# Half of a subtraction moved from the vector engine to GpSimd in a two-layer graph attention kernel

**Profiler page.** The page is one execution under the profiler, slowest core; times in us unless marked ns, Lnnn a source line. Parts: engine busy times, 40 slices in busy tenths (PEclk is TensorE's granted clock), DMA queues, the critical chain, the costliest instruction groups (busy, mean ns, idle before and its releaser), DMA issues.

```text
span 2078.0 us, 49359 instructions
## 1 busy us (share of the span) xinstructions
PE 1964.9 (95%) x16000; PEld 1882.2 (91%) x16000; DVE 1732.0 (83%) x2883; ACT 1387.1 (67%) x3313; POOL 649.8 (31%) x1164
## 2 busy tenths in 40 slices
PE   5799999999999999998999989999999999999997
PEld 3798999989999899998999989999899998999987
DVE  2677889878898788987889878898888977899997
ACT  4765757667576775767757686576866668566754
POOL 4340524415143240523406233051332414234000
PEclk9899999999999999999999999999999999999999
DMA  4736401173011830127210371114701156000100
GB/s 108 159 60 132 93 2 47 47 163 72 2 50 45 175 61 17 41 56 172 47 32 27 68 173 32 33 32 83 170 16 38 37 100 155 2 22 11 42 21 31
DMA packets 76893, 138.89 MB, mean 67 GB/s; under 512 B 5952, under 2 KB 55872, under 8 KB 76608
## 3 DMA queue, kind: packets, MB, share of 16 engines
q0 software_dynamic: 18432, 67.12, 18.7%
q1 hardware_dynamic: 58176, 68.30, 10.3%
HBM read 185.60 MB, written 16.91 MB: 97 GB/s over the span
## 4 chain that ended last, share of the span: by engine, by line
PE 73%; DVE 9%; DMA 9%; issue 6%; ACT 2%; POOL 2%; DVEq 0%; SPq 0%; POOLq 0%; ACTq 0%
PE acc L819 19%; PE acc L821 18%; PE acc L820 18%; PE ps_w L781 10%; DMA adj_in<-in_adj 8%; PE ps_a L757 5%; DVE g_lo L420 4%; DVE g_full L405 3%; PE ps_h L769 2%; POOL rstd L371 1%; ACT g_hi L662 1%; DMA x_in<-in_x 1%; PE acc L781 0%; PE ps_h L802 0%; POOL vareps L369 0%
## 5 line engine op out<-in xcount | busy, mean ns | idle before, releaser
L819 PE MATMUL acc<-v_hi,g_hi 128*128 128x258 f32 x4096 | 1223.4, 299 | 36.1 <-DVE g_lo L420 23.1
L821 PE MATMUL acc<-v_hi,g_lo 128*128 128x258 f32 x4096 | 1165.1, 284 | 0.0
L820 PE MATMUL acc<-v_lo,g_hi 128*128 128x258 f32 x4096 | 1163.3, 284 | 0.0
L662 ACT ACTIVATE g_hi<-g_full 128x1024 fp32r<-128x1024 f32 x512 | 542.1, 1059 | 538.5 <-PE acc L821 484.6
L819 PEld LDWEIGHTS acc<-v_hi,g_hi 128*128 128x128 f32 x4096 | 782.3, 191 | 52.4 <-DVE g_lo L420 30.2
L420 DVE TENSOR_TENSOR g_lo<-g_full,g_hi 128x1024 fp32r<-128x1024 f32 x512 | 625.5, 1222 | 195.7 <-ACT g_hi L662 188.4
L820 PEld LDWEIGHTS acc<-v_lo,g_hi 128*128 128x128 f32 x4096 | 783.1, 191 | 2.2
L405 DVE SCALAR_TENSOR_TENSOR g_full<-beta_b,r_col,adj_t 128x512 f32<-128x512 f32 x1024 | 738.4, 743 | 51.8 <-DMA beta_b<-beta_rows 15.6
L821 PEld LDWEIGHTS acc<-v_hi,g_lo 128*128 128x128 f32 x4096 | 780.5, 191 | 0.0
L369 POOL TENSOR_TENSOR vareps<-moment,eps 128x1 f32<-128x1 f32 x256 | 126.4, 494 | 774.8 <-DVE moment L438 773.0
L781 PE MATMUL ps_w<-wcat,hcol 128*128 128x258 f32 x960 | 250.4, 383 | 0.0
(11 more groups left out here) (65 smaller groups left out, 1382.6 us busy)
## 6 DMA issues: line engine op xcount, KB each, us to landing
adj_in<-in_adj POOLq DMA_DIRECT2D x128, 512.0 KB, 5.3
x_in<-in_x SPq DMA_DIRECT2D x128, 128.0 KB, 2.1
xres<-in_x SPq DMA_DIRECT2D x32, 512.0 KB, 6.2
out_x<-xres SPq DMA_DIRECT2D x32, 512.0 KB, 3.4
beta_b<-beta_rows SPq DMA_DIRECT2D x16, 768.0 KB, 5.1
beta_b<-beta_rows SPq DMA_DIRECT2D x16, 256.0 KB, 4.5
wcat<-in_L_gnn_W SPq DMA_DIRECT2D x2, 256.0 KB, 8.3
g_full<-in_L_gnn_a SPq DMA_DIRECT2D x2, 256.0 KB, 8.6
```

Source lines behind the costliest of these rows:

```text
L662: nc.scalar.activation(g_hi[:, s % GS, :, :], g_full[:, s % GS, :, :], ACT.Copy).then_inc(g_hi_made, 1)
L819: nc.tensor.matmul(acc[t][:, 0:FW], hi, v_hi[:, kt, :], start=(kt == 0), stop=False)
L820: nc.tensor.matmul(acc[t][:, 0:FW], hi, v_lo[:, kt, :], start=False, stop=False)
L821: ins = nc.tensor.matmul(acc[t][:, 0:FW], lo, v_hi[:, kt, :], start=False, stop=(kt == T - 1))
```

**Starting point.**

| what | value |
|---|---|
| time, median of three | 2078.99 us |
| the profiled execution, its span | 2078.0 us |
| TensorE matmul busy | 1964.9 us, 95% |
| vector engine busy | 1732.0 us, 83%, 2883 instructions |
| ScalarE busy | 1387.1 us, 67% |
| GpSimd busy | 649.8 us, 31%, 1164 instructions |
| granted TensorE clock | 9 tenths or more in 39 of 40 slices, 8 in one |
| adjacency load, issue to landing | 5.3 us median, 128 loads |

**Computes.**

```python
def layer(x, adj, W, a1, a2):               # N = 2048, F = 256, eight graphs
    h  = maximum(layernorm(x), 0)
    Wh = h @ W
    e  = leaky_relu((Wh @ a1)[:, :, None] + (Wh @ a2)[:, None, :], 0.2)
    e  = where(adj == 0, -large, e)
    return softmax(e, axis=-1) @ Wh
x = x + layer(x, adj, ...)                  # layer 0
x = x + elu(layer(x, adj, ...))             # layer 1
```

**Change tried.** The subtraction of step s was one vector instruction over both source tiles (128x1024). Now the vector engine subtracts the first source tile (128x512) and GpSimd the second one (128x512), each with a semaphore. TensorE waits for the first ahead of the first source tile's matmuls and for the second ahead of the second's. In GpSimd's program the subtraction stands first in each step, ahead of the adjacency load and of the norm's four instructions; it waits for the rounding and for the matmuls of the step two before. The vector engine waits for GpSimd's semaphore too before it writes `g_full` again.

```diff
+        g_lo_odd_made = sem("g_lo_odd_made")
...
+            def edge_rest_odd(ph, s):
+                k = STEPS * ph.p + s
+                pool.wait_ge(g_hi_made, k + 1)
+                wait(pool, pair_done, k - GS + 1)
+                nc.gpsimd.tensor_tensor(g_lo[:, s % GS, 1, :], g_full[:, s % GS, 1, :],
+                                        g_hi[:, s % GS, 1, :].bitcast(F32), ALU.subtract).then_inc(g_lo_odd_made, 1)
+
             def phase(ph):
                 for s in range(STEPS):
+                    edge_rest_odd(ph, s)
                     for graph, t in adj_jobs(ph, s):
                         adj_load(graph, t)
...
                     wait(dve, g_lo_made, STEPS * ph.p + NQ * c + m - GS + 1)
+                    wait(dve, g_lo_odd_made, STEPS * ph.p + NQ * c + m - GS + 1)
...
-                nc.vector.tensor_tensor(g_lo[:, s % GS, :, :], g_full[:, s % GS, :, :],
-                                        g_hi[:, s % GS, :, :].bitcast(F32), ALU.subtract).then_inc(g_lo_made, 1)
+                nc.vector.tensor_tensor(g_lo[:, s % GS, 0, :], g_full[:, s % GS, 0, :],
+                                        g_hi[:, s % GS, 0, :].bitcast(F32), ALU.subtract).then_inc(g_lo_made, 1)
...
+                pe.wait_ge(g_lo_odd_made if i else g_lo_made, STEPS * ph.p + s + 1)
                 if i == 0:
-                    pe.wait_ge(g_lo_made, STEPS * ph.p + s + 1)
```

**Predicted.** The prediction took TensorE to bound the kernel, with the vector engine becoming the limit after the change. It summed 2079 - 23 (waits returned) + 70 (later loads) + 70 (contention) to about 2195 us, range 2085 to 2310 in 8 of 10 cases.

**After the run.** New time over old: 1.109, so slower.

The changed kernel takes 2307.15 us (median of four runs, 2298.13 to 2310.88), the kernel before 2078.89 us in the same comparison: 1.109 times as long, 95% interval 1.106 to 1.112. The profiled execution took 2298.13 us, with a span of 2296.4 us.

The account below looks back on a forecast made before the run.

Parts of the forecast that it names:

- TensorE bounds the kernel, and 23 us of its waits on the vector engine's subtraction come back: TensorE, busy 95% of the span, sets the time; of the halved subtraction's saving only 23.1 us of its waits can return directly.
- Loads go out 1.5 to 2 us later, half of it shows: +70 us: GpSimd's adjacency loads, behind rounding and subtraction, go out later; with two buffers about half shows: 112 loads times 0.6 us.
- GpSimd's 512 columns cost 0.6 to 2.2 us, say 1.4: GpSimd's half of the subtraction, priced at 1.4 us from the 539 ns it took for 128 columns.
- The engines hold each other, and the vector engine becomes the limit: +70 us: GpSimd's subtraction and vector instructions delay each other, so the vector engine's step exceeds the mean step: about +70 us.
- the step of 4.17 us: The vector engine's time per step: 3.38 us busy, minus 0.61 given away, plus 1.4 held out, against a mean of 4.06.

**Why the prediction was right in its direction, and where its terms missed.**

The forecast was 2195 us, 2085 to 2310, slower; 2307 us was measured, in the range by only 3 us and 112 us above the likeliest time. The main cause of the loss is that GpSimd's adjacency loads lost their lead, because the subtraction that waits for ScalarE's rounding was put ahead of them in GpSimd's program. With the load moved back ahead of the subtraction, and nothing else changed, the kernel took 2178.8 us, 128 us less than the change. With the order alone, no subtraction on GpSimd but a wait for the rounding and tiny instructions ahead of each load, the kernel before went from 2077 to 2220.7 us, and TensorE's wait for adjacency tiles from 38.6 to 144 us (151 us in the changed kernel).

Point by point (the kernel runs 16 phases of 32 steps; in a step the vector engine makes the weights `g_full` with two instructions, ScalarE rounds them, and the low half is the subtraction):

- *TensorE bounds the kernel, and 23 us of its waits on the vector engine's subtraction come back.* The bound held over the whole kernel (TensorE busy 88%, the vector engine 82%), the credit did not: those waits rose from 23.1 to 69.9 us. This term of the sum failed in its sign. Halving an instruction helps a wait only if the engine reaches it earlier, and here the two instructions ahead of it grew from 743 to 944 ns on average. Where the vector engine kept the whole subtraction and GpSimd only the delay, they took 744 ns and the wait was 26.7 us.
- *Loads go out 1.5 to 2 us later, half of it shows: +70 us.* The mechanism was right and the size was the main miss: 128 us by taking it away, 144 us by adding it alone. By the 128 it is 58 of the 112 us by which the forecast fell short. One part is the sum itself: 112 loads were counted at 0.6 us, while half of 1.5 to 2 us is 0.75 to 1.0, which gives 84 to 112 us (TensorE's waits for loads rose by 112.5). The other part is that the sum priced a delay in the steady run of loads. It missed that GpSimd used to run ahead between the groups of loads. In one such group the first two loads went out 14.6 us ahead of TensorE's use before; after, the first went out 5.2 us ahead, with a wait of 3.34 us. The ten steps in which a phase loads nine of its successor's tiles took 43.0 us before, 55.9 after, 43.7 with the load ahead and 56.3 with the order alone (from the rounding of step 21 to that of step 31, mean of six phases).
- *GpSimd's 512 columns cost 0.6 to 2.2 us, say 1.4.* They took 1.26 us at the least and 1.64 on average: a fair price.
- *The engines hold each other, and the vector engine becomes the limit: +70 us.* It was right that they do. In the last phase, which has no adjacency loads and no layer norm, 31 steps went from 100.5 to 115.8 us; they took 100.6 where GpSimd only did a 128x1 addition and memsets in each step. There the vector engine was the limit already. Over the whole kernel it did not become so: the step of 4.17 us that was forecast for it against a mean step of 4.06 (by itself worth 58 us, not 70) was 3.66 us of busy time in a step of 4.49, since the forecast took 1.4 us a step as held out and by these numbers it was about 0.9. With the loads put right 102 us stay. On TensorE they are 45.7 us more of waits for the vector engine's half, 21.6 of waits for loads, and 33.3 of busy time. That the rest without the load waits, about 80 us, is near the 70 is partly luck, since the step by which the 70 were reached failed. What makes the vector engine late, its longer instructions or its waits for GpSimd's semaphore, the runs don't part. In the changed kernel the profile puts 56.9 us of these waits down to GpSimd's subtraction, and 39.0 us more to the instruction that follows it on GpSimd, which `g_full` does not depend on; in one such place, at 968.1 us, a subtraction of 2.39 us had just ended. With the subtraction last in GpSimd's step (2185.9 us) ScalarE's waits for the norm's scale fell from 83.9 to 14.2 us and nothing was gained.
- *Where the reasoning was incomplete.* Nothing was set down for TensorE running longer on the same matmuls. It did by 54.2 us; the mean granted clock went from 0.984 to 0.971. The clock is not all of it: with the subtraction last TensorE was busy 25.5 us longer than before at a clock of 0.985. What the rest is stays open.

**What to carry to other kernels.**

An engine that issues loads is part of the prefetch: before giving it work, look in its own waits for how early it arrives at each load, and put an instruction that waits for late data behind the loads, not ahead of them. Here that one order was worth more than everything else in the change. And moving work to GpSimd next to a vector engine that is busy with two-input instructions is priced by what the untouched instructions become (743 to 944 ns on average here), not only by the half that is taken away.

**What the runs showed of the hardware that was not expected.**

How much the two engines stretch each other shows in the timeline of the last phase of the changed kernel. GpSimd, then the vector engine:

```profile
2233.77 1.43 POOL L383 TENSOR_TENSOR g_lo<-g_full,g_hi 128x512 fp32r<-128x512 f32 x1 [2.48 <-ACT g_hi L672]
2236.85 1.29 POOL L383 TENSOR_TENSOR g_lo<-g_full,g_hi 128x512 fp32r<-128x512 f32 x1 [1.64 <-ACT g_hi L672]
```

```profile
2231.76 0.68 DVE L430 TENSOR_TENSOR g_lo<-g_full,g_hi 128x512 fp32r<-128x512 f32 x1
...
2233.97 1.78 DVE L430 TENSOR_TENSOR g_lo<-g_full,g_hi 128x512 fp32r<-128x512 f32 x1
2235.68 1.34 DVE L496 COPY_PREDICATED acc_sb<-alone,wh_mean 128x1028 f32<-128x1028 uint8 x1
2236.92 2.43 DVE L415 SCALAR_TENSOR_TENSOR g_full<-beta_b,r_col,adj_t 128x512 f32<-128x512 f32 x2
```

A vector subtraction of 0.68 us that started 0.2 us behind GpSimd's took 1.78 us and ended 0.55 us after it: that fits an instruction held until GpSimd was done. A pair of `g_full` instructions, some 1.4 us alone (1.42 at 2232.64 us, most of it with GpSimd idle), took 2.43. Earlier in the same run it is the other way round, the vector engine and then GpSimd:

```profile
1000.74 0.68 DVE L430 TENSOR_TENSOR g_lo<-g_full,g_hi 128x512 fp32r<-128x512 f32 x1
```

```profile
1000.83 1.75 POOL L383 TENSOR_TENSOR g_lo<-g_full,g_hi 128x512 fp32r<-128x512 f32 x1
```

The vector subtraction that started first kept its 0.68 us, and GpSimd's, 0.09 us behind it, took 1.75 where its shortest is 1.26. The Trainium skill's SBUF — State Buffer (Who interferes with whom) has it that a vector instruction with two SBUF inputs contends with a GpSimd instruction that reads SBUF, and not with one that only writes it. The runs agree: 1114 ns for the `g_full` instructions of the last phase beside GpSimd's subtraction, 750 ns beside its memsets and one 128x1 addition a step, and 877 ns beside reads whose result no engine waits for. Over the whole kernel the layer norm's statistics, which read one tile, took 420 ns before and 418 after; but another that reads one tile, of 128x4, went from 150 to 416, which no run explains.

Four reads of 112 columns in a step were slower on GpSimd than one of 512: 2.9 us in all, at least 413 ns each and 2.87 us at the longest, against 1.64 us. They are not the same work cut up (they write bfloat16 from other tiles, and each waits for the one before), so the cause is not shown. The `g_full` instructions were stretched less beside them, in the last phase to 877 ns.
